# Turned one-hots in bf16 alone, and fp32 target rows split in three bf16 parts, in a four-layer graph kernel

**Profile.** How to read it: one execution, slowest core, us unless ns; L and a number is a source line. 1 busy time by engine, 2 the same in 40 slices (tenths; PEclk the granted TensorE clock), 3 DMA queues, 4 the chain that set the end, 5 groups by cost and what they waited for, 6 DMA issues and landing times. The chain is left out here.

```text
span 4449.7 us, 62266 instructions
## 1 busy us (share of the span) xinstructions
PE 2586.4 (58%) x11228; PEld 1919.2 (43%) x11229; DVE 2447.9 (55%) x5946; ACT 997.1 (22%) x2693; POOL 2145.6 (48%) x2429
## 2 busy tenths in 40 slices
PE   0003555537566664788885731688888644556565
PEld 0002444422465563455554610455555443445433
DVE  6105555553577777444445656566666754555523
ACT  0001444430000000344440000455555410000011
POOL 0002777750666773477772000655555217777600
PEclk9996656665666666788888855788888865655555
DMA  8113666650666664244444401766666404444500
GB/s 112 7 8 117 228 225 232 225 146 3 199 185 189 190 186 93 77 119 117 114 117 140 133 7 55 229 210 207 207 208 208 107 16 127 133 126 134 114 4 14
DMA packets 424212, 586.37 MB, mean 132 GB/s; under 512 B 171266, under 2 KB 256325, under 8 KB 420453
## 3 DMA queue, kind: packets, MB, share of 16 engines
q1 hardware_dynamic: 297269, 321.64, 24.2%
q0 software_dynamic: 93184, 249.12, 20.1%
q10 hardware_dynamic: 33696, 14.92, 1.3%
HBM read 437.92 MB, written 153.91 MB: 133 GB/s over the span
## 5 line engine op out<-in xcount | busy, mean ns | idle before, releaser
L1058 PE MATMUL l3e_ps_o<-l3e_gat,l3e_hot 128*128 128x258 f32 x1664 | 506.4, 452 | 87.8 <-DVE l3e_gat L2258 73.1
L979 POOL DMA_INDIRECT l3e_gat<-t_z,l3e_idx x416 | 408.6, 982 | 297.9 <-PE l3e_ps_o L1058 176.2
L979 POOL DMA_INDIRECT l1e_gat<-t_kv,l1e_idx x416 | 406.5, 977 | 174.2 <-issue 115.6
L1919 POOL DMA_INDIRECT t_msg<-l2m_msg,l2m_idx x416 | 407.3, 979 | 131.2 <-issue 85.2
L682 POOL DMA_INDIRECT l0e_gat<-t_hr,l0e_idx x416 | 412.1, 991 | 112.7 <-issue 91.8
L979 POOL DMA_INDIRECT l3f_gat<-t_zo,l3f_idx x416 | 405.4, 974 | 123.7 <-issue 109.1
L1058 PEld LDWEIGHTS l3e_ps_o<-l3e_gat,l3e_hot 128*128 128x128 f32 x1664 | 349.8, 224 | 212.6 <-ACT l3e_gat L2264 100.1
L1171 DVE TENSOR_TENSOR l_acc<-l_acc,l3e_ps_o 128x516 f32 x416 | 287.1, 690 | 189.9 <-PE l3e_ps_o L1058 180.1
L2264 ACT ACTIVATE l3e_gat<-l3e_gat 128x128 f32<-128x128 f32 x1248 | 367.0, 389 | 0.0
L855 PE MATMUL l0e_ps_o<-l0e_gat,l0e_hot 128*128 128x128 f32 x832 | 188.1, 397 | 249.5 <-ACT l0e_gat L874 248.6
L855 PEld LDWEIGHTS l0e_ps_o<-l0e_gat,l0e_hot 128*128 128x128 f32 x832 | 160.8, 288 | 287.4 <-issue 236.8
(11 more groups left out here) (495 smaller groups left out, 5123.9 us busy)
## 6 DMA issues: line engine op xcount, KB each, us to landing
t_msg<-l0e_blank SPq DMA_DIRECT2D x26, 1056.0 KB, 4.6
t_hot<-l0e_hot SPq DMA_DIRECT2D x104, 256.0 KB, 2.6
t_hot_t<-l0e_hot_t SPq DMA_DIRECT2D x104, 256.0 KB
l1e_hot_t<-t_hot_t SPq DMA_DIRECT2D x104, 256.0 KB
l1e_hot<-t_hot SPq DMA_DIRECT2D x104, 256.0 KB, 3.6
l2m_hot_t<-t_hot_t SPq DMA_DIRECT2D x104, 256.0 KB
l3e_hot<-t_hot SPq DMA_DIRECT2D x104, 256.0 KB, 2.7
l3f_hot<-t_hot SPq DMA_DIRECT2D x104, 256.0 KB, 2.8
```

Of the source, the lines that this page charges most:

```text
L979: pool.indirect_dma_start(out=gat[:, p, u, :], out_offset=None, in_=table, in_offset=bass.IndirectOffsetOnAxis(ap=idx[:, p, u:u + 1], axis ...
L1058: ins = pe.matmul(ps_o[:, b + k, 0:banks_w], lhsT=lhs, rhs=gat[:, m.r, u, k * banks_w:(k + 1) * banks_w], start=True, stop=True)
L1919: pool.indirect_dma_start(out=t_msg, out_offset=bass.IndirectOffsetOnAxis(ap=idx[:, q, u:u + 1], axis=0), in_=msg[:, q, u, :], in_offset=N ...
```

**Timings so far.**

| | before |
|---|---|
| median of 3 runs | 4455.52 us |
| profiled execution | 4451.56 us |
| its span in the trace | 4449.7 us |
| TensorE matmul / weight load busy | 2586.4 / 1919.2 us |
| VectorE busy | 2447.9 us |
| ScalarE busy | 997.1 us |
| GpSimd busy | 2145.6 us |
| DMA traffic | 586.37 MB |
| mean granted TensorE clock | 0.713 of full speed |

**Task.**

```python
edge_index = jnp.stack([src, dst])
x = _layernorm(x + _L0_gnn_ref(x, ...))            # h[dst] += (x @ W[rel])[src] * weight
x = _layernorm(x + _L1_gnn_ref(x, ...))            # attention, 8 heads
x = _layernorm(x + _L2_gnn_ref(x, edge_index, ...)) # filtered messages
x = _layernorm(x + _L3_gnn_ref(x, ...))            # attention, 4 heads, then 1, and a GRU

# L1: the query row of an edge's target is needed at the edge
att = ((q[dst] + edge_weight[:, None, None] * rel_att[None]) * k[src]).sum(-1) * inv_sqrt_dk
...
# L2: the row of an edge's target is needed at the edge, the sum goes to its source
h = x @ W_in
W_ij = (ssp(f_ij[:, 0, :] @ Wf1 + bf1) @ Wf2 + bf2) * f_ij_cutoff
out = jax.ops.segment_sum(h[idx_j] * W_ij, idx_i, num_segments=x.shape[0])
```

**Change tried.** The turned one-hots are stored in bf16 alone: ScalarE copies each turned quad (four tiles) once, and the fp32 store and its HBM tensor are gone. `l1e` and `l2m` load the bf16 ones, half the bytes. Their target rows are kept as three bf16 parts whose sum is the fp32 value (`split3`: cast, subtract, cast, subtract, cast on VectorE), made in l1n and l2n per step of five blocks, and each spread is three bf16 matmuls that accumulate in PSUM in place of one fp32 matmul. In l1n the split comes behind the step's other VectorE work, from a scratch of the scaled queries in SBUF; in l2n it takes the place of the five copies and reads PSUM.

```diff
@@ first_sums
-                sp.wait_ge(copied, (i * 4 + (q + 1)) * 2)
-                sp.dma_start(t_hot_t[:, at], hot_t[:, q, :]).then_inc(kept_t[q], 16)
+                sp.wait_ge(copied, i * 4 + (q + 1))
+                sp.nop(nofuse=True)
                 sp.dma_start(t_hot_tb[:, at], hot_tb[:, q, :]).then_inc(kept_t[q], 16)
...
-                wait(act, kept_t[q], i * 32)
-                act.copy(hot_t[:, q, :], ps_t[:, q % 2, :]).then_inc(copied, 1)
+                wait(act, kept_t[q], i * 16)
                 act.copy(hot_tb[:, q, :], ps_t[:, q % 2, :]).then_inc(copied, 1)
@@ attend
-                hot_t = SB(st, name + "_hot_t", [P, 4, G, P], F32 if by_quad else BF16)
+                hot_t = SB(st, name + "_hot_t", [P, 4, G, P], BF16)
...
                 if by_quad:
-                    o = ps_q[:, q % 2, u * wn:(u + 1) * wn]
+                    for k in range(3):
+                        ins = pe.matmul(ps_q[:, q % 2, u * wn:(u + 1) * wn], lhsT=hot_t[:, q, u, :],
+                                        rhs=node_rows[:, k, bass.ds(ks[u] * wn, wn)],
+                                        start=k == 0, stop=k == 2)
@@ l1n
-                    link(dve.tensor_scalar(q_all[:, bass.ds(b * D, D)], s["ps"][:, u, 2 * D:3 * D], scale, None, ALU.mult))
+                    link(dve.tensor_scalar(s["q"][:, u, :], s["ps"][:, u, 2 * D:3 * D], scale, None, ALU.mult))
...
+                split3(dve, link, s["q"][:], s["q"][:],
+                       [q_parts[:, k, bass.ds(i * W5, W5)].rearrange("p (u d) -> p u d", d=D) for k in range(3)])
@@ l2n
-                for u in range(NBU):
-                    dve.wait_ge(s["mm"], i * NBU + (u + 1))
-                    link(move(dve, h_all[:, bass.ds((i * NBU + u) * D, D)], s["ps"][:, u, 0:D]))
+                dve.wait_ge(s["mm"], i * NBU + NBU)
+                split3(dve, link, s["ps"][:, :, 0:D], s["rest"][:],
+                       [h_parts[:, k, bass.ds(i * NBU * D, NBU * D)].rearrange("p (u d) -> p u d", d=D) for k in range(3)])
@@ messages
-                    hot_t = SB(s2, name + "_hot_t", [P, 4, G, P])
+                    hot_t = SB(s2, name + "_hot_t", [P, 4, G, P], BF16)
...
-                                    ins = pe.matmul(ps_n[:, b, u, :], lhsT=hot_t[:, r, u, :],
-                                                    rhs=h_all[:, bass.ds(ks[u] * D, D)], start=True, stop=True)
+                                    for k in range(3):
+                                        ins = pe.matmul(ps_n[:, b, u, :], lhsT=hot_t[:, r, u, :],
+                                                        rhs=h_parts[:, k, bass.ds(ks[u] * D, D)],
+                                                        start=k == 0, stop=k == 2)
```

More of the change, by code:

```diff
@@ L53, in gnn_program @@
     t_hot = dram("t_hot", (P, T * P))
-    t_hot_t = dram("t_hot_t", (P, T * P))
     t_hot_tb = dram("t_hot_tb", (P, T * P), BF16)
@@ L699, in first_sums @@
                 hot = SB(st, name + "_hot", [P, 4, G, P])
-                hot_t = SB(st, name + "_hot_t", [P, 4, G * P])
                 hot_tb = SB(st, name + "_hot_tb", [P, 4, G * P], BF16)
@@ L745, in _ @@
                             sp.wait_ge(kept[q], 16 * STEPS)
-                            sp.wait_ge(kept_t[q], 32 * STEPS)
+                            sp.wait_ge(kept_t[q], 16 * STEPS)
                     @block.vector
@@ L836, in turn @@
                             pe.wait_ge(hot_ready, i * 4 + (q + 1))
-                            wait(pe, copied, (i * 4 + (q - 1)) * 2)
+                            wait(pe, copied, i * 4 + (q - 1))
                             for u in range(G):
@@ L949, in attend @@
                 flags_in = [sem(name + f"_flags_in{r}") for r in range(2)]
-                turned_hot = t_hot_t if by_quad else t_hot_tb
                 def blocks(engine_type, t0, n):
@@ L999, in turned_hots @@
                                 sp.dma_start(hot_t[:, q, :, :].rearrange("p g e -> p (g e)"),
-                                             turned_hot[:, bass.ds((c.n * CH + q * G) * P, G * P)])\
+                                             t_hot_tb[:, bass.ds((c.n * CH + q * G) * P, G * P)])\
                                     .then_inc(hot_t_in[q], 16)
@@ L1038, in spread_quad @@
                                 if by_quad:
-                                    o = ps_q[:, q % 2, u * wn:(u + 1) * wn]
+                                    for k in range(3):
+                                        ins = pe.matmul(ps_q[:, q % 2, u * wn:(u + 1) * wn], lhsT=hot_t[:, q, u, :],
+                                                        rhs=node_rows[:, k, bass.ds(ks[u] * wn, wn)],
+                                                        start=k == 0, stop=k == 2)
                                 else:
                                     o = ps_q[:, c.r, (q * G + u) * wn:(q * G + u + 1) * wn]
-                                ins = pe.matmul(o, lhsT=hot_t[:, q, u, :], rhs=node_rows[:, bass.ds(ks[u] * wn, wn)],
-                                                start=True, stop=True)
+                                    ins = pe.matmul(o, lhsT=hot_t[:, q, u, :], rhs=node_rows[:, bass.ds(ks[u] * wn, wn)],
+                                                    start=True, stop=True)
                             ins.then_inc(spread, 1)
@@ L1670, in gnn_program @@
         with ExitStack() as st:
-            q_all = SB(st, "l1_q", [P, NB * D])
+            q_parts = SB(st, "l1_q_parts", [P, 3, NB * D], BF16)
             w_all = SB(st, "l1_w", [P, 3 * D])
@@ L1713, in scratch @@
                 return {"kv": SB(s_, "l1_kv", [P, NB, KV]), "t": SB(s_, "l1_t", [P, D]), "r": SB(s_, "l1_r", [P, H1]),
+                        "q": SB(s_, "l1_q", [P, NBU, D]),
                         "ps": PS(s_, "l1_ps", [P, NBU, 512]), "mm": sem("l1_mm")}
@@ L1736, in store @@
                 return 1
-            node_stage("l1n", blocks_of(X), 1, tensor, vector, 5 * NBU, nothing, scratch, store=store)
+            node_stage("l1n", blocks_of(X), 1, tensor, vector, 5 * NBU + 5, nothing, scratch, store=store)
             acc = SB(st, "l1_acc", [P, NB * (D + H1)])
@@ L1763, in weigh @@
                 return dve.tensor_tensor(v, v, rows[:, :, 2 * D:KV].unsqueeze(3).to_broadcast([P, G, H1, DK]), ALU.mult)
-            attend("l1e", t_kv, KV, H1, q_all, D, D + H1, acc, score, 3, True, weights_at, fades, 2, weigh)
+            attend("l1e", t_kv, KV, H1, q_parts, D, D + H1, acc, score, 3, True, weights_at, fades, 2, weigh)
             upd = SB(st, "l1_upd", [P, NB, D])
@@ L1861, in _ @@
                         dve.sem_inc(split, 1)
-            h_all = SB(st, "l2_h", [P, NB * D])
+            h_parts = SB(st, "l2_h_parts", [P, 3, NB * D], BF16)
             def scratch(s_):
-                return {"ps": PS(s_, "l2_ps", [P, NBU, 512]), "mm": sem("l2_mm")}
+                return {"ps": PS(s_, "l2_ps", [P, NBU, 512]), "mm": sem("l2_mm"), "rest": SB(s_, "l2_rest", [P, NBU, D])}
             def tensor(pe, s, i, xt):
@@ L1873, in vector @@
             def vector(dve, link, s, i):
-                for u in range(NBU):
-                    dve.wait_ge(s["mm"], i * NBU + (u + 1))
-                    link(move(dve, h_all[:, bass.ds((i * NBU + u) * D, D)], s["ps"][:, u, 0:D]))
-            node_stage("l2n", blocks_of(X), 1, tensor, vector, NBU, nothing, scratch)
+                dve.wait_ge(s["mm"], i * NBU + NBU)
+                split3(dve, link, s["ps"][:, :, 0:D], s["rest"][:],
+                       [h_parts[:, k, bass.ds(i * NBU * D, NBU * D)].rearrange("p (u d) -> p u d", d=D) for k in range(3)])
+            node_stage("l2n", blocks_of(X), 1, tensor, vector, 5, nothing, scratch)
             def messages(name):
@@ L1942, in body @@
                                     sp.dma_start(hot_t[:, q, :, :].rearrange("p g e -> p (g e)"),
-                                                 t_hot_t[:, bass.ds(t0 * P, G * P)]).then_inc(hot_t_in[q], 16)
+                                                 t_hot_tb[:, bass.ds(t0 * P, G * P)]).then_inc(hot_t_in[q], 16)
                             sp.wait_ge(features_in, 16)
```

**After the run.** The edit cost 1.1% of the run time.

The kernel after takes 4506.57 us (median of 4 runs, 4499.09 to 4508.35), the kernel before on the same chip 4457.53 us (median of 4, 4452.72 to 4463.65): a ratio of 1.0106, 95% interval 1.0088 to 1.0124. The change makes the kernel slower by about 1.1%.

The account below looks back on a forecast made before the run. The prediction took GpSimd to pace the first edge and message stages, VectorE the attention stage, and VectorE's step to hold TensorE in the node stages: 4455.5 + 15 + 11 - 8 = 4474 us, between 4450 and 4488.

Parts of the forecast that it names:

- 15 us in the attention's node stage: Attention's node stage: three casts and two subtractions behind VectorE's step, with hand-offs about 3.1 us a step, add 15 us.
- 11 us in the second layer's: Second layer's node stage: a step goes from 3.20 to 5.4 us with the split between matmuls, 11 us more in all.
- The step that failed: Attention stage: VectorE's product never sat idle, so shorter spread matmuls release nothing; 3 us gained for odd waits.
- the dropped copy, the dropped store and the shorter spread buy little there: First edge stage and second layer's message stage: GpSimd's gathers and scatters set the pace, so lighter work gains 5 us.
- The rival in which a spread cut by half brings the sums forward by 0.8 us a chunk: Attention stage: 0.8 us off each of 52 chunks, 42 us, about 4435 us; faster by over 0.3% had 0.17.

**Why the kernel became slower, and where the prediction went wrong.**

The forecast was 4474 us, and the kernel took 4506.57 us, against 4457.53 before: the direction was right, and the loss, 49.0 us by these medians and 41.7 us against twenty later runs of the kernel before, is more than twice the 18.5 us that were forecast. Two causes make it up: the split of the target rows in the two node stages, 33.3 of the 46.2 us by which the touched stages grew in the traces, and a lower TensorE clock in the attention stage, 17.1 us. The first was foreseen and priced 7.3 us too low. The second was not foreseen, and it is the larger part of the miss.

The split first. The forecast said that TensorE waits in the node stages for VectorE's step to end, so that the split's casts and subtractions would lie on the path, 15 us in the attention's node stage and 11 us in the second layer's. That mechanism was right and both terms were too small: 17.9 us (107.4 to 125.3) and 15.4 us (20.7 to 36.1). With one cast in place of the split both stages gave back 32.7 us together (to 110.3 and 18.4) and the kernel took 4471.91 us, a ratio of 1.0015 to before. In the attention's node stage the hand-offs were left out: the forecast's own prices, two subtractions at 0.83 us and three casts at 0.55, already make 3.31 us a step, more than the 3.1 us in which it counted the hand-offs too. The instructions took 15.7 us in all (fifteen casts of 0.494 us, ten subtractions of 0.826), and with the hand-offs TensorE's wait ahead of a step grew by 3.62 us, from 1.35 to 4.97. The granted clock there was 0.50 before and after, so it added nothing. In the second layer's, a step was forecast at 5.4 us, with the 1.35 us that its fp32 matmuls took before, and measured 6.40 us. There TensorE was idle for 3.16 us in each step, its granted clock fell from 0.84 to 0.60 of full speed, and the same matmuls took 1.76 to 2.47 us.

The step that failed is the one on the attention stage. The forecast gave it a gain of up to 3 us, because VectorE's product with the spread rows never waited; the stage lost 17.1 us (668.5 to 685.6). The row was read correctly, it is 0.0 after as well, but it does not follow from "VectorE does not wait for the spread" that the stage does not depend on the spread. The spread was also what kept TensorE's clock up. With three bf16 matmuls a tile in place of an fp32 one, the stage's granted clock fell from 0.67 to 0.62, that is, TensorE spent more of its time at 1.2 GHz and less at 2.4. In each chunk of 16 tiles, VectorE waits for small matmuls that turn boundary values of its running maxima into a row, and then for others that turn the carried values back into columns. Ahead of the row matmuls in TensorE's queue stand fp32 sums that the change leaves alone. These went from 1.63 to 2.14 us a chunk, and VectorE waited 24.7 us for the rows instead of 11.6, and 11.2 for the columns instead of 7.6: 16.7 of the 17.1 us.

The runs show both links. With the spread issued twice over in this stage, TensorE having more to do, the clock rose to 0.81, the wait for the rows fell to 3.3 us, and the stage took 653.1 us, the whole kernel 4476.72. With only one of the three parts spread the clock fell to 0.55 and the stage took 687.2 us, not less. And with the order of the queue changed alone, the sums behind the row matmuls, the wait was 1.1 us and the stage 661.9 us at a clock of 0.63, shorter than before the change at 0.67. It was not free of the clock even so: VectorE still waited 13.0 us for the columns, against 5.0 with the spread issued twice.

A gate on TensorE's clock is described in the Trainium skill, "TensorE: Matmul & The Clock Gate", section "What's actually happening": the throttled state is the default, and the engine's own activity releases it. The trace agrees: the sums take about 1.19 us at a granted clock of 1.00 and about 2.18 at 0.50, and of 25 chunks 21 had the short length with the spread issued twice, 8 before the change, none after it or with one part.

The remaining steps. That GpSimd's gathers and scatters pace the first edge stage and the message stage, so that the dropped copy, the dropped store and the shorter spread buy little there, held: 1.2 and 3.0 us were gained where 5 were forecast, the 1.2 being no more than repeats differ by. The rival in which a spread cut by half brings the sums forward by 0.8 us a chunk did not come about: the spread's busy time fell from 173.8 to 161.8 us, not by half, and the sums became slower. It also counted 52 chunks where the rows say 26 (x26 for instructions issued once a chunk), and 4474 less its 42 us is 4432, not 4435. So the sum was 15 + 11 - 8 by the forecast and 17.9 + 15.4 + 17.1 - 1.2 - 3.0 = 46.2 us in the two traces.

Open is why the clock falls by just this much when TensorE gets less to do: the runs show four points (spread work in falling order: 0.81, 0.67 before the change with fp32, 0.62, 0.55), not the rule behind them. The new order of the queue was not run in the kernel before, where the wait for the rows was 11.6 us.

**What to carry to other kernels.**

Work that never makes the pacing engine wait may still set how fast its neighbours in the same queue run: before making TensorE's work lighter, look at the granted clock of the stage and at what stands in its queue ahead of a result that the pacing engine needs. If such a result waits behind bulk work, issuing it first can take the wait away (24.7 to 1.1 us here, and the stage 23.7 us shorter at the same clock). And a one-time preparation in a short stage with a serial loop counts in full: leaving out two casts and two subtractions a step, ten steps in all, gave back 32.7 us here, more than the lighter edge stages gained.

**What was not expected of the hardware.**

More matmuls made TensorE's stage shorter. In the attention stage, 832 spread matmul records in fp32 (two for each tile) left a clock of 0.67, 1248 in bf16 a clock of 0.62, and 2496 in bf16 a clock of 0.81, with less total busy time of TensorE (416.79 us) than 1248 (440.75 us). Busy time alone says little here, though: with one cast in place of the split, where the three matmuls of a tile read the same part, 1248 took it to 398.84 us at the same 0.62. In the trace with the spread issued twice, the same 24 spread matmuls of a quad took 2.77 us at a granted clock of 0.50 and, a few us later, 1.77 us at 1.00.

A cast of 128x640 fp32 values to bf16 on VectorE took 0.49 to 0.56 us from SBUF and 0.82 us from PSUM, as long as a subtraction of that size (0.83 us).
